# Attention stage of a recurrent layer: the engines' loops over the batches written out

### Which function is being tuned?

```python
def _L0_attn_ref(x, norm_w, w_q, w_k, w_v, w_out, scorer_w, scorer_b):
    ...
    q, k, v = (proj(w_q), proj(w_k), proj(w_v))
    ...
    ll = jnp.where(cm, ll, NEG).reshape(B, H, S, W)
    ...
    lg = jnp.where(gmask, lg, NEG)
    attn = jax.nn.softmax(jnp.concatenate([ll, lg], axis=-1), axis=-1)
    a_loc = attn[..., :W].reshape(B, H, nW, W, W)
    o = jnp.einsum('bhnqk,bhnkd->bhnqd', a_loc, vw).reshape(B, H, S, HD)
    o = o + jnp.einsum('bhsg,bhgd->bhsd', attn[..., W:], vg)
    o = o.transpose(0, 2, 1, 3).reshape(B, S, H * HD)
    return x + jnp.einsum('bse,ed->bsd', o, w_out)
...
x = L0_attn_x
xn = _layernorm(x, axis=-1)
s = _L0_attn_ref(xn, L0_attn_norm_w, ...)
g = _silu(_L0_ffn_ref(xn, L0_ffn_router_w, ...))
x = x + s * g
```

### What does the change do?

In the five streams of the attention stage the hardware loop becomes a Python loop, so each batch's instructions are written into the program, with addresses and wait values as constants. Every compute instruction, every transfer and their order on each engine stay; the loops' branches and register arithmetic of this stage go. The loops of the other two stages stay.

```diff
--- before.py
+++ after.py
@@ -1178,7 +1178,7 @@
                 load(0)
-                with sp.Fori(0, B - 1) as b:
+                for b in range(B - 1):
                     finish(b)
                     sp.wait_ge(out_stored, b * (PIECES * DMA) + PIECES * DMA)
                     load(b + 1)
@@ -1366,7 +1366,7 @@
                 pe.wait_ge(wout_loaded, HG * DMA)
-                with pe.Fori(1, B - 1) as b:
+                for b in range(1, B - 1):
                     for g in range(G):
                         step(b, g)
@@ -1516,7 +1516,7 @@
-                with dve.Fori(1, B - 1) as b:
+                for b in range(1, B - 1):
                     for g in range(G):
                         step(b, g)
@@ -1586,7 +1586,7 @@
-                with act.Fori(1, B - 1) as b:
+                for b in range(1, B - 1):
                     for g in range(G):
                         step(b, g)
@@ -1663,7 +1663,7 @@
-                with pool.Fori(1, B - 1) as b:
+                for b in range(1, B - 1):
                     for g in range(G):
                         step(b, g)
```

### What did one profiled run look like?

The page is one execution under the profiler, slowest core; times in us unless marked ns, Lnnn a source line. Parts: engine busy times, 40 slices in busy tenths (PEclk is TensorE's granted clock), DMA queues, the critical chain, the costliest instruction groups (busy, mean ns, idle before and its releaser), DMA issues.

```text
span 766.7 us, 21675 instructions
## 1 busy us (share of the span) xinstructions
PE 724.6 (95%) x7106; PEld 619.5 (81%) x7106; DVE 518.7 (68%) x2109; ACT 441.2 (58%) x1467; POOL 437.3 (57%) x581
## 2 busy tenths in 40 slices
PE   3999999998999998899999999999999999999996
PEld 2888888887999987678877887887887887888875
DVE  5986777653444442777598597598598598598684
ACT  3233333323334324588597587588588588588683
POOL 4585555546223330387577577577577586587572
PEclk9999999998999999999999999999999999999999
DMA  8930000003043311000001001001001001001001
GB/s 187 292 113 29 21 25 25 28 28 107 15 139 105 122 32 49 2 22 9 12 13 38 10 11 36 10 11 36 10 11 36 10 14 33 10 18 29 12 20 42
DMA packets 44589, 33.93 MB, mean 44 GB/s; under 512 B 4704, under 2 KB 39520, under 8 KB 44512
## 3 DMA queue, kind: packets, MB, share of 16 engines
q1 hardware_dynamic: 39552, 23.48, 11.0%
q0 software_dynamic: 4096, 8.40, 3.8%
q10 hardware_dynamic: 864, 1.18, 0.6%
HBM read 20.98 MB, written 12.06 MB: 43 GB/s over the span
## 4 chain that ended last, share of the span: by engine, by line
PE 43%; DVE 7%; issue 5%; POOL 3%; ACT 1%; DVEq 0%; POOLq 0%; ACTq 0%
PE bank L1294 7%; PE bank L1305 7%; PE bank L1262 6%; PE bank L180 5%; PE bank L182 4%; PE bank L181 4%; PE bank L1244 4%; PE bank L1238 3%; PE bank L1272 3%; DVE sm L1394 2%; POOL prob L1623 1%; ACT ex L1539 1%; DVE kT L1414 1%; DVE qT L1412 1%; DVE late L1431 1%
## 5 line engine op out<-in xcount | busy, mean ns | idle before, releaser
L1539 ACT ACTIVATE ex<-sm,nmx 128x160 f32<-128x160 f32 x512 | 211.5, 420 | 11.7 <-DVE nmx L1394 11.6
L1623 POOL TENSOR_TENSOR prob<-ex,rec 128x512 f32<-128x512 f32 x128 | 133.3, 1041 | 125.9 <-DVE rec L1403 122.8
L1394 DVE CUSTOM_DVE_ANT_0 sm<-bank,maskb 128x160 f32<-128x160 f32 x512 | 133.2, 321 | 39.7 <-PE bank L1244 27.5
L1557 ACT ACTIVATE pT<-bank 128x512 f32<-128x512 f32 x128 | 73.0, 591 | 97.1 <-PE bank L1294 97.1
L632 ACT ACTIVATE sil<-bank 128x512 f32<-128x512 f32 x64 | 38.3, 598 | 109.6 <-PE bank L182 107.2
L1539 ACT ACTIVATION_READ_ACCUMULATOR ex<-sm,nmx 128x1 f32 x512 | 99.0, 193 | 0.0
L348 POOL DMA_INDIRECT xg_dram<-xn_all,dest_all x64 | 65.1, 1017 | 29.9 <-issue 16.8
L1294 PE MATMUL bank<-ident,prob 128*128 128x128 f32 x512 | 74.9, 277 | 2.3 <-POOL probg L1623 2.0
L1632 POOL DMA_INDIRECT g_st<-eo_dram,gd x64 | 62.6, 978 | 21.0 <-issue 12.7
L672 PEld LDWEIGHTS bank<-wsd,acts 128*128 128x128 f32 x512 | 66.3, 191 | 10.2 <-DVE acts L527 5.6
L527 DVE TENSOR_TENSOR acts<-sil,bank 128x512 f32<-128x512 f32 x64 | 43.5, 686 | 41.2 <-PE bank L182 34.0
(11 more groups left out here) (229 smaller groups left out, 1788.6 us busy)
## 6 DMA issues: line engine op xcount, KB each, us to landing
xg_dram<-zeros SPq DMA_DIRECT2D x1, 2560.0 KB, 10.8
xgr<-xg_dram SPq DMA_DIRECT2D x8, 320.0 KB, 3.5
eo_dram<-late SPq DMA_DIRECT2D x8, 320.0 KB, 2.8
wge<-in_L_ffn_rg SPq DMA_DIRECT2D x8, 256.0 KB, 3.8
wue<-in_L_ffn_ru SPq DMA_DIRECT2D x8, 256.0 KB, 4.5
wde<-in_L_ffn_rd SPq DMA_DIRECT2D x8, 256.0 KB, 2.9
xn_all<-in_L_attn_x SPq DMA_DIRECT2D x8, 128.0 KB, 4.0
xg_dram<-xn_all,dest_all POOLq DMA_INDIRECT x64
```

The lines of the kernel that those rows point to most:

```text
L1394: t = dve.tensor_tensor_reduce(out=sm[w % 2][:, c0 + c, :], in0=o[:, c * KEYS:(c + 1) * KEYS], in1=maskb[:, w, :], scale=-1.0, scalar=BIG, ...
L1539: t = act.activation(ex[w % 2][:, c, :], sm[w % 2][:, c, :], ACT.Exp, bias=nmx[w % 2][:, c:c + 1], scale=-1.0, accum_out=ssum[w % 2][:, c: ...
L1557: act.activation(dst, o[:], ACT.Copy).then_inc(turn_evac, 1)
L1623: t = pool.tensor_tensor(dst[:, w, :, :], ex[w % 2][:, :, k0:k1], rec[w % 2][:].unsqueeze(2).to_broadcast([P, HG, k1 - k0]), ALU.mult)
```

### How fast was the old version?

| | |
|---|---|
| time, median of 3 runs | 768.41 us (768.17 to 769.22) |
| the profiled execution's own time | 768.58 us |
| its span, first to last instruction | 766.7 us |
| busy share of the span, TensorE (PE) | 95% |
| VectorE (DVE) | 68% |
| ScalarE (ACT) | 58% |
| GpSimd (POOL) | 57% |
| mean granted TensorE clock | 0.989 |
| instructions in the profile | 21675 |
| transfers of instructions, both queues | 77 packets, 0.88 MB, 0.5% of the 16 DMA engines' span |

### What happened to the run time?

Run time went down by 0.94%.

| | before | after |
|---|---|---|
| time, median | 768.82 us (768.17 to 769.45, 4 runs) | 761.84 us (761.17 to 761.98, 4 runs) |
| ratio, 95% interval | | 0.9906 (0.9891 to 0.9921) |
| span of the profiled execution | 766.7 us | 760.3 us |

The kernel is 7.0 us faster; the forecast was 762.6 us. The page of the kernel after: span and records, PE's busy row, the two queues that carry instructions, and the chain's shares by engine.

The account below looks back on a forecast made before the run. The prediction took TensorE to bound the attention stage and only the five back edges to cost time: 768.4 - 5 x 1.15 (5.8) = 762.6 us, with nothing for register arithmetic or fetching; 8 times in 10 between 760.5 and 765.5 us.

Parts of the forecast that it names:

- TensorE sets the pace, so only what reaches TensorE counts: Attention stage, between two batches: TensorE busy 54.88 of 56.10 us, VectorE 42.58; only time loops add to TensorE's path counts.
- The cost is VectorE's lateness at the five back edges: Loop over batches 1 to 6: VectorE's first masking comes 1.1 to 1.4 us late, and most of this reaches TensorE.
- A back edge is worth 1.15 us on the path, 5.8 us in all: Attention loop: pitch 56.30 us over back edges less 55.15 over the exit gives 1.15 us, five times: 5.8 us saved.
- Register arithmetic inside a batch costs nothing: Attention loop bodies: register instructions priced at nothing, as they lie on engines with slack or hide behind matmuls.
- The exit into written-out code is a clean measure of the gain: From looped batch 6 to written-out batch 7: the pitch of 55.15 us served as that without a back edge.
- Six more batches of new code cost no fetch stalls: Written-out attention streams: nothing added for fetching; the contrary case, 2 us stall a batch, gave 774.6 us; slower had chance 0.05.

### Why the kernel became faster, and where the forecast was off

The main cause: before the change, VectorE's attention loop no longer held its first instructions at each of its five back edges (the branches from the end of the loop's body to its top) and had to fetch them again. Its sequencer, the part that hands out its instructions, stood for 2.69 to 3.18 us after the branch, VectorE began the new batch's masking after 2.0 to 2.5 us of idle time, and TensorE, which needs the masked scores' banks back and is busy 55 of 56 us of a batch, got part of it. The pitch, the time from VectorE's read of the output projection in one batch to the same read in the next, shows this edge by edge: for stops of 3.03, 3.18, 2.98, 2.69 and 2.71 us it was 56.44, 56.57, 56.35, 56.07 and 56.09 us. Between the shortest stop and the longest lie 0.49 us, and between their pitches 0.50 us: from 2.69 us on, whatever was added to the stop was added whole to the batch. Written out, the stream is loaded ahead and never jumps. With VectorE's loop alone written out the kernel took 761.87 us, the time of the full change (761.84); with all loops written out but VectorE's it took 767.99 us, against 768.52 for the kernel before, run beside it. And with every loop kept, but VectorE's body moved 64 instructions on in its stream by waits that run once ahead of it, the gap after the branch was 0.22 to 0.25 us, no instructions were fetched in the loop, and the time was 765.09 us against 768.62.

The Trainium skill ("Runtime: NRT & Kernel Launch", section "Instruction fetch mechanics") states the mechanism: instructions are fetched ahead in sequence only, and a taken branch whose target is no longer in the small window stops the engine until it is fetched. The trace agrees, with about 3 us a time. The Trainium skill gives, in the same section, a window of two blocks of 16 KiB for engines but TensorE; here VectorE's transfers are of 8 KB, one for each 122 to 137 records, so the block that is fetched is half of that here. A body that, counted by these transfers, reaches across three such blocks stayed in through five back edges, and one that reaches across four did not; how many blocks VectorE holds is not shown beyond this.

Point by point:

- *TensorE sets the pace, so only what reaches TensorE counts.* Right. TensorE's idle time in a stretch of one batch fell from 1.22 to 0.22 us and the pitch by 1.38 us, while its busy time stayed (54.88 to 54.68 us).
- *The cost is VectorE's lateness at the five back edges.* Right, and shown by the two runs that split the change: 761.87 us with VectorE's loop alone written out, 767.99 with all loops but VectorE's.
- *A back edge is worth 1.15 us on the path, 5.8 us in all.* Right in order, too high in size. The forecast took the loop's pitch, 56.30 us, less that over the loop's exit, 55.15 us. With the body moved by 64 instructions, so that nothing is fetched again, the pitch is 55.42 us, and the refetch alone is 56.30 - 55.42 = 0.88 us a turn, 4.4 us in all. With two batches in VectorE's body a turn with a back edge took 1.2 us more than one without; so what a refetch costs is not one fixed number.
- *Register arithmetic inside a batch costs nothing.* This step failed. With VectorE's body looped and no refetch (moved by 64, or two batches in the body and no branch between them) the pitch was 55.4 us; with its addresses and wait values as constants it was 55.03 us. That is 55.42 - 55.03 = 0.39 us a batch, 1.95 us in all. It falls at the turn of the batch: from TensorE's products with the global values in the last step to those in the next batch's first step it is 12.56 us with the body moved by 64 and 12.27 us with VectorE's loop alone written out, in the step after that 19.32 against 19.22, and in the other two steps 11.77 us in both. Which wait carries it is not shown. The other engines' loops add 55.03 - 54.92 = 0.11 us a batch, 0.55 us in all. The parts make 4.40 + 1.95 + 0.55 = 6.90 us. That they meet the 6.91 us of the five pitches proves nothing, since each part is the difference between one kernel and the next; and the last part does not show in the times (761.87 against 761.84 us).
- *The exit into written-out code is a clean measure of the gain.* Only half. The pitch over the exit still holds three steps of register code and a turn of 1.9 us from the branch to VectorE's next record, in which it waits for TensorE. So it stood 0.23 us above the 54.92 us that a batch takes when all is written out, and 5 x 0.23 = 1.15 us is the gap between the forecast and the measured gain. That the gap is so small is partly luck: the back edges were priced 1.35 us too high (5.75 for 4.40), and 2.5 us were priced at nothing.
- *Six more batches of new code cost no fetch stalls.* Right. Instructions loaded rose from 0.88 to 1.22 MB, and no pitch after the change is over 55.1 us.

What stays open: why the back edges of the body of two batches cost 1.2 us each and those of one batch 0.88 (with stops of 3.01 and 2.98 us in the one, 2.69 to 3.18 in the other, the stop alone does not explain it). Open too is how many blocks ScalarE's loop lay across when 110 waits lengthened its body to 336 records; it was not fetched again. That a body must lie across four blocks to be lost rests on the counts between transfers and on two shifts, by 64 and by 16 instructions.

### What carries over to other kernels?

Where a loop's first instruction comes late and the profile names "issue", compare the time from the branch to the engine's next sequencer record with that of the other engines, and look for instruction transfers right behind the branch. If they are there, write out that one engine's loop first: here the other engines' loops gave nothing that the times could show. The length of the body in instructions isn't the whole of it, its place in the stream counts too, so an edit ahead of a loop can move the time by more than the edit is worth (here from 765.09 to 778.25 us between two shifts), and a comparison of two looped kernels should look at this first.

### What did the runs show of the hardware that was not expected?

- Sixteen instructions added once ahead of a loop made the kernel 9.6 us slower, sixty-four made it 3.5 us faster, with the same loop. The sixty-four took 0.1 us each and delayed the stage; the loop's five turns by themselves were 4.4 us shorter in the trace.
- The two blocks after a jump are not fetched together: with VectorE's loop body moved by 16 instructions the branch is at 474.30 us and their transfers start at 475.31 and 478.04 us, the second after execution has begun again at 477.41. A short first block therefore gives a second stop (1.49 us).
- TensorE's loop of 744 records besides its matmuls turned with no transfer on queue 8, and its straight code comes in transfers of 16 KB there, one for some 260 records: 27 of them from 418 to 698 us when written out, at no cost in pitch.
